# Node moments computed in place on table rows that end in a one, with eight buffers and x of twelve blocks loaded a stage early

### What is the reference?

```python
x = _layernorm(x + _L0_gnn_ref(x, edge_index, ...), axis=-1)      # 50000 x 128
# in _L1_gnn_ref:
e_aggr = sums / jnp.maximum(cnt, 1.0)                             # 50000 x 96
h = jnp.concatenate([x, e_aggr, u[batch]], axis=1)
h = h @ W1 + b1
mu = jnp.mean(h, axis=0)
var = jnp.mean((h - mu) ** 2, axis=0)
h = (h - mu) * jax.lax.rsqrt(var + BN_EPS) * gamma + beta
h = jax.nn.relu(h)
return h @ W2 + b2
```

### What was edited?

The table's rows get a 225th column that holds a one: the constant fill writes it, and the tiles that stage b scatters carry it. With that the loaded tile F of stage c has the form that the moments product wants. Stage c adds x to it in place, and H0, the memsets of its ones and ScalarE's copy of the edge means are gone. F is now free for its next load when the moments product is done. Stage c has eight buffers in place of six. The x of the first twelve blocks goes to the twelve tiles `hb`, `v` and `o` of stage d, loaded by the queue of SP at the end of stage b; so stage c loads no x for those blocks.

```diff
-def pipeline(eng, total, body, nb=NB, peel=1):
+def pipeline(eng, total, body, nb=NB, peel=1, head=1):
...
+    FW = YW + 1
...
-    ye_tab = nc.dram_tensor("y_e_by_node", [NT, YW], f32).ap()
+    ye_tab = nc.dram_tensor("y_e_by_node", [NT, FW], f32).ap()
...
+        hb, vd, o = ([sb(f"{name}_d{b}", [P, BR, D]) for b in range(NB)] for name in ("hb", "v", "o"))
+        ahead = [*hb, *vd, *o]
+        AHEAD = len(ahead)
+        x_ahead = sem("c_x_loaded_in_advance")
...
-        fill_ye = fills.enter_context(nc.sbuf_tensor("fill_ye", [P, FILL_R, YW], f32))
+        fill_ye = fills.enter_context(nc.sbuf_tensor("fill_ye", [P, FILL_R, FW], f32))
...
+                    pool.memset(fill_ye[:, :, YW:FW], 1.0)
...
-            ye = tb("ye", [P, TG, YW])
+            ye = tb("ye", [P, TG, FW])
...
                     pipeline(sp, GROUPS, body, peel=3)
+                    for k in range(AHEAD):
+                        sp.dma_start(ahead[k][:, :, :], x[k * BLK:(k + 1) * BLK, :]
+                                     .rearrange("(p r) c -> p r c", r=BR)).then_inc(x_ahead, 16)
...
+                    for b in range(NB):
+                        dve.memset(ye[b][:, :, YW:FW], 1.0)
...
-        CB = 6
+        CB = 8
+
+        def landed(n, b, f):
+
+            early = len(range(b, AHEAD, CB))
+            return 16 * f if isinstance(n, int) and n < AHEAD else 32 * f - 16 * early
...
-            F = tb("F", [P, BR, YW])
-            H0 = tb("H0", [P, BR, FW])
+            F = tb("F", [P, BR, FW])
...
                 def load(n, b, f):
                     pr, rr = size(n)
-                    wait(sp, s_done, n - CB + 1)
-                    wait(sp, e_done, n - CB + 1)
+                    if not (isinstance(n, int) and n < AHEAD):
+                        wait(sp, s_done, n - CB + 1)
+                        hold(sp)
+                        sp.dma_start(xb[b][0:pr, 0:rr, :], rows_of(x, n, D)).then_inc(blk_in[b], 16)
+                    wait(sp, m_done, n - CB + 1)
                     hold(sp)
-                    sp.dma_start(xb[b][0:pr, 0:rr, :], rows_of(x, n, D)).then_inc(blk_in[b], 16)
-                    sp.dma_start(F[b][0:pr, 0:rr, :], rows_of(ye_tab, n, YW)).then_inc(blk_in[b], 16)
+                    sp.dma_start(F[b][0:pr, 0:rr, :], rows_of(ye_tab, n, FW)).then_inc(blk_in[b], 16)
...
-                for b in range(CB):
-                    last = dve.memset(H0[b][:, :, YW:FW], 1.0)
-                last.then_inc(ones_set, 1)
...
                 def add(n, b, f):
                     pr, rr = size(n)
-                    dve.wait_ge(blk_in[b], 32 * f)
-                    wait(dve, m_done, n - CB + 1)
-                    dve.scalar_tensor_tensor(H0[b][0:pr, 0:rr, 0:D], xb[b][0:pr, 0:rr, :], 2.0,
-                                             F[b][0:pr, 0:rr, 0:D], ALU.mult, ALU.add).then_inc(s_done, 1)
+                    early = isinstance(n, int) and n < AHEAD
+                    if early:
+                        dve.wait_ge(x_ahead, 16 * AHEAD)
+                    dve.wait_ge(blk_in[b], landed(n, b, f))
+                    xn = ahead[n] if early else xb[b]
+                    y = F[b][0:pr, 0:rr, 0:D]
+                    dve.scalar_tensor_tensor(y, xn[0:pr, 0:rr, :], 2.0, y, ALU.mult, ALU.add).then_inc(s_done, 1)
...
-                def edge_part(n, b, f):
-                    pr, rr = size(n)
-                    act.wait_ge(blk_in[b], 32 * f)
-                    wait(act, m_done, n - CB + 1)
-                    act.activation(H0[b][0:pr, 0:rr, D:YW], F[b][0:pr, 0:rr, D:YW], ACT.Copy
-                                   ).then_inc(e_done, 1)
-
                 def body(t):
                     root(*t)
                     staged(UNITS, norm, t, -1, CB)
-                    edge_part(*t)
...
-                        last = pe.matmul(psG[:, 0:FW], H0[b][0:pr, j, 0:D], H0[b][0:pr, j, :], start=first,
+                        last = pe.matmul(psG[:, 0:FW], F[b][0:pr, j, 0:D], F[b][0:pr, j, :], start=first,
                                          stop=end)
```

More of the change, by code:

```diff
@@ L36, in shift @@
     return n + d, (b + d) % nb, f + (b + d) // nb
-def pipeline(eng, total, body, nb=NB, peel=1):
+def pipeline(eng, total, body, nb=NB, peel=1, head=1):
     loops = total // nb - peel
-    for n in range(nb):
+    for n in range(head * nb):
         body(unit(n, nb))
-    with eng.Fori(1, loops) as i:
+    with eng.Fori(head, loops) as i:
         for b in range(nb):
@@ L1242, in build_gnn @@
         fills.close()
-        FW = YW + 1
         def size(n):
@@ L1279, in build_gnn @@
             blk_in = sems("c_block_loaded", CB)
-            e_done = sem("c_edge_part_copied")
-            ones_set = sem("c_ones_set")
             s_done = sem("c_sum_ready")
@@ L1307, in build_gnn @@
             xd = tb("xb", [P, BR, D])
-            Fd = tb("F", [P, BR, YW])
-            hb = tb("hb", [P, BR, D])
+            Fd = tb("F", [P, BR, FW])
             hT_hi, hT_lo = tb("hT_hi", [P, BLK], 2, f32r), tb("hT_lo", [P, BLK], 2, f32r)
@@ L1313, in build_gnn @@
             aH = tb("aH", [P, 2, BLK], 2)
-            vd = tb("v", [P, BR, D])
-            o = tb("o", [P, BR, D])
             st6d = tb("st6", [P, BR, 6])
@@ L1357, in load @@
                     pr, rr = size(n)
-                    wait(sp, s_done, n - CB + 1)
-                    wait(sp, e_done, n - CB + 1)
+                    if not (isinstance(n, int) and n < AHEAD):
[3 more added lines that the diff above has]
+                    wait(sp, m_done, n - CB + 1)
                     hold(sp)
-                    sp.dma_start(xb[b][0:pr, 0:rr, :], rows_of(x, n, D)).then_inc(blk_in[b], 16)
-                    sp.dma_start(F[b][0:pr, 0:rr, :], rows_of(ye_tab, n, YW)).then_inc(blk_in[b], 16)
-                pipeline(sp, UNITS, lambda t: load(*t), CB)
+                    sp.dma_start(F[b][0:pr, 0:rr, :], rows_of(ye_tab, n, FW)).then_inc(blk_in[b], 16)
+                pipeline(sp, UNITS, lambda t: load(*t), CB, head=2)
             def c_vector(dve):
-                for b in range(CB):
-                    last = dve.memset(H0[b][:, :, YW:FW], 1.0)
-                last.then_inc(ones_set, 1)
                 for w, hi, lo in ((vx, vx_hi, vx_lo), (ve, ve_hi, ve_lo)):
@@ L1386, in stats @@
                     for j in range(rr):
-                        last = dve.bn_stats(st6[b][0:pr, j, :], H0[b][0:pr, j, 0:D])
+                        last = dve.bn_stats(st6[b][0:pr, j, :], F[b][0:pr, j, 0:D])
                     last.then_inc(small, 1)
@@ L1423, in c_vector @@
                 add(*unit(0, CB))
-                pipeline(dve, UNITS, body, CB)
+                pipeline(dve, UNITS, body, CB, head=2)
                 invert(*unit(UNITS - 1, CB))
@@ L1437, in norm @@
                     for j in range(rr):
-                        h0 = H0[b][0:pr, j, 0:D]
+                        h0 = F[b][0:pr, j, 0:D]
                         last = act.activation(h0, h0, ACT.Identity, bias=h0_s[0:pr, bass.ds(n * BR + j, 1)],
@@ L1452, in body @@
                     staged(UNITS, norm, t, -1, CB)
-                    edge_part(*t)
-                pipeline(act, UNITS, body, CB)
+                pipeline(act, UNITS, body, CB, head=2)
                 norm(*unit(UNITS - 1, CB))
             def c_tensor(pe):
-                pe.wait_ge(ones_set, 1)
                 for k in range(2):
@@ L1465, in gram @@
                     pe.wait_ge(n_done, n + 1)
-                    pe.wait_ge(e_done, n + 1)
                     for j in range(rr):
@@ L1469, in gram @@
                         end = isinstance(n, int) and n == BLOCKS
-                        last = pe.matmul(psG[:, 0:FW], H0[b][0:pr, j, 0:D], H0[b][0:pr, j, :], start=first,
+                        last = pe.matmul(psG[:, 0:FW], F[b][0:pr, j, 0:D], F[b][0:pr, j, :], start=first,
                                          stop=end)
                     last.then_inc(m_done, 1)
-                pipeline(pe, UNITS, lambda t: gram(*t), CB)
+                pipeline(pe, UNITS, lambda t: gram(*t), CB, head=2)
             def n_tensor(pe):
@@ L1543, in load @@
                     sp.dma_start(xd[b][0:pr, 0:rr, :], rows_of(x, n, D)).then_inc(d_in[b], 16)
-                    sp.dma_start(Fd[b][0:pr, 0:rr, :], rows_of(ye_tab, n, YW)).then_inc(d_in[b], 16)
+                    sp.dma_start(Fd[b][0:pr, 0:rr, :], rows_of(ye_tab, n, FW)).then_inc(d_in[b], 16)
                 pipeline(sp, UNITS, lambda t: load(*t))
```

### What did one profiled run look like?

How to read it: one execution, slowest core, us unless ns; L and a number is a source line. 1 busy time by engine, 2 the same in 40 slices (tenths; PEclk the granted TensorE clock), 3 DMA queues, 4 the chain that set the end, 5 groups by cost and what they waited for, 6 DMA issues and landing times. The chain is left out here.

```text
span 1589.3 us, 36764 instructions
## 1 busy us (share of the span) xinstructions
PE 1287.1 (81%) x8875; PEld 1173.2 (74%) x8875; DVE 1264.9 (80%) x4841; ACT 1111.9 (70%) x3108; POOL 704.1 (44%) x693
## 2 busy tenths in 40 slices
PE   0677677377777777877738888899999999999998
PEld 0555455367777777766627666799999999999997
DVE  5788888466766767766549999889999999999997
ACT  0565555377777777744529999868787888878887
POOL 5777777467777777777710000012212222221221
PEclk9855655588888888887759999999999999999999
DMA  3899988444444444433159999744444445445441
GB/s 85 293 328 320 306 307 308 133 130 136 136 134 133 139 132 136 134 115 113 68 223 355 348 342 345 283 145 170 181 177 176 172 177 185 167 181 177 176 173 55
DMA packets 187587, 309.82 MB, mean 195 GB/s; under 512 B 50796, under 2 KB 119118, under 8 KB 184572
## 3 DMA queue, kind: packets, MB, share of 16 engines
q1 hardware_dynamic: 152835, 239.29, 43.8%
q0 software_dynamic: 21952, 43.39, 9.0%
q10 hardware_dynamic: 12749, 26.56, 4.4%
HBM read 207.81 MB, written 106.36 MB: 198 GB/s over the span
## 5 line engine op out<-in xcount | busy, mean ns | idle before, releaser
L1552 POOL TENSOR_TENSOR hb_d<-F_d,c_bc 128x640 f32<-128x640 f32 (+1 forms) x79 | 121.6, 1539 | 645.3 <-DVE F_d L1667 645.3
L581 POOL DMA_INDIRECT xg_b<-x_by_slot,idx_b x196 | 187.5, 956 | 85.3 <-issue 63.3
L1612 ACT ACTIVATE aH_d<-psH_d,bn_shift,bn_scale 128x320 f32<-128x320 f32 x314 | 181.5, 613 | 60.7 <-ACT o_d L1635 37.7
L593 POOL DMA_INDIRECT y_e_by_node<-ye_b,pidx_b x196 | 195.6, 998 | 63.0 <-issue 61.5
L1470 PE MATMUL psO_d<-H_c 128*128 128x225 f32 (+1 forms) x782 | 171.2, 366 | 43.8 <-ACT H_c L1439 43.8
L581 POOL DMA_INDIRECT xg_a<-in_x,idx_a x180 | 178.2, 990 | 61.0 <-issue 48.5
L1470 PEld LDWEIGHTS psO_d<-H_c 128*128 128x128 f32 (+1 forms) x782 | 143.7, 191 | 71.1 <-ACT H_c L1439 69.7
L1593 PE MATMUL psO_d<-v,aH_d 128*128 128x128 f32 x1564 | 193.8, 279 | 1.1 <-ACT aH_d L1612 1.1
L1593 PEld LDWEIGHTS psO_d<-v,aH_d 128*128 128x128 f32 x1564 | 189.0, 191 | 1.6 <-issue 1.2
L1635 ACT ACTIVATE o_d<-v_d,nmr_d,r_d 128x128 f32<-128x128 f32 x391 | 159.3, 482 | 40.6 <-DVE nmr_d L1709 40.6
L1439 ACT ACTIVATE H_c<-H_c,h_s,h_r 128x128 f32<-128x128 f32 x391 | 158.6, 481 | 0.0
(11 more groups left out here) (236 smaller groups left out, 3749.5 us busy)
## 6 DMA issues: line engine op xcount, KB each, us to landing
y_e_by_node<-fill_ye SPq DMA_DIRECT2D x23, 1904.0 KB
F_c<-y_e_by_node SPq DMA_DIRECT2D x78, 560.0 KB, 4.5
F_d<-y_e_by_node SPq DMA_DIRECT2D x78, 560.0 KB, 3.8
xb_c<-in_x SPq DMA_DIRECT2D x78, 320.0 KB, 3.3
xb_d<-in_x SPq DMA_DIRECT2D x78, 320.0 KB, 2.8
out<-o_d ACTq DMA_DIRECT2D x78, 320.0 KB, 2.2
x_by_slot<-x_a SPq DMA_DIRECT2D x49, 256.0 KB, 3.3
x1r_b<-x_by_slot SPq DMA_DIRECT2D x49, 256.0 KB
```

The lines of the kernel that those rows point to most:

```text
L581: pool.indirect_dma_start(rows[b][:, j, :], None, table, bass.IndirectOffsetOnAxis(ap=idx[b][:, j:j + 1], axis=0)).then_inc(gat[b], 16)
L593: pool.indirect_dma_start(table, bass.IndirectOffsetOnAxis(ap=idx[b][:, j:j + 1], axis=0), rows[b][:, j, :], None, bounds_check=top, oob_i ...
L1552: pool.tensor_tensor(hb[b][0:pr, 0:rr, :], Fd[b][0:pr, 0:rr, 0:D], bc(c2_bc[0:pr, :], pr, rr), ALU.add).then_inc(hb_done, 1)
L1612: act.activation(aH[b % 2][:, k, cols], psH[k][:, 0:w], ACT.Relu, bias=bn_shift[:, k:k + 1], scale=bn_scale[:, k:k + 1]).then_inc(a_done, 1)
```

### How fast was the old version?

| what | before |
|---|---|
| median of 3 runs | 1588.4 us (1588.0 to 1588.41) |
| profiled execution, its own time | 1591.06 us |
| its span | 1589.3 us |
| busy share of the span: PE, DVE, ACT, POOL | 81%, 80%, 70%, 44% |
| first load of stage c issued | at 812.5 us of the span |
| last moments product of stage c | ends at about 1028.9 us |
| one load of stage c: table rows, x | 560 KB, 320 KB |
| share of the chain that ended last: PE, DVE, ACT | 34%, 8%, 2% |

### What was predicted before the run?

The prediction took ScalarE with its copy to bound stage c, VectorE next. Its terms, 13 + 3 + 1 - 1, gave 16 us off 1588.4, so 1572.5 us, with a range of 1567 to 1584 us.

### What happened to the run time?

The edit hardly moved the run time (-0.31%).

| | before | after |
|---|---|---|
| median, runs side by side | 1589.57 us (17 runs, 1586.83 to 1594.37) | 1586.04 us (17 runs, 1580.56 to 1588.61) |
| profiled execution, its own time | 1591.06 us | 1580.56 us |
| span of the profile | 1589.3 us | 1578.8 us |
| stage c, first load issued to last moments product | 812.5 to 1028.9: 216.4 us | 810.8 to 1018.6: 207.8 us |
| last moments product to the end | 560.4 us | 560.2 us |

The ratio is 0.9969, with a 95% interval from 0.9959 to 0.9979: the kernel is 4.9 us faster (3.3 to 6.5). The two medians by themselves lie 3.5 us apart, inside that interval. The forecast was 16 us and 1572.5 us.

A forecast was written before the change was run, and what follows sets the result against it.

The forecast's parts named there:

- ScalarE sets the pace: Stage c: ScalarE, busy 147.31 of 150 us at 2.63 us a block, bounds it; its copy takes 0.59 us a block.
- VectorE's 2.44 to 2.47 us a block: Stage c: with the copy gone, VectorE is next to set the pace, at 2.44 to 2.47 us a block.
- Its work per block does not change: Stage c: VectorE does the same work per block after the change, so 2.44 to 2.47 us is expected.
- 72 blocks gain 12 to 14 us: Stage c past its first five or six blocks: some 72 blocks gain 0.17 to 0.19 us each.
- The start of the stage, 3 us: Start of stage c: with x present only 560 KB a block must land, less than VectorE's pace; about 3 us gained.
- ScalarE no longer lags at the end, 1 us: End of stage c: ScalarE is no longer behind there, which gives about 1 us.
- The transfers follow: Stage c: transfers keep up at 880 KB in 2.45 us, 368 GB/s; the stage's start moved 415.
- 1 us for the early loads in stage b: End of stage b: early x loads, 3.8 MB or 11 us, fall where transfers are light; 1 us of cost allowed.
- Stage d stays: Stage d: bound by TensorE, so its time does not change.
- Wide rows: Fill and stage c loads: 900-byte rows slow table transfers, 5% on both ending near 1600 us; chance of slower 0.08.

### Why was the prediction wrong?

The change made the kernel 4.9 us faster (3.3 to 6.5), where 16 us was forecast. The main cause: in the kernel before, the copy of the edge means on ScalarE was not what held stage c at 2.61 us a block. VectorE in its hardware loop needed that time too. With the copy alone taken out, the pace stayed at 2.62 us, the end of stage c got 1.3 us shorter, and the kernel 2.1 us faster (0.2 to 3.8). In the kernel after, 48 of 79 blocks still run in a loop, at 2.58 us each. With stage c of the kernel after written out, the pace fell to 2.44 us, stage c went from 207.8 to 201.8 us, and the kernel gained 4.5 us more.

Step by step (a sum is VectorE's 2x + y of one block, and a turn is one pass of the hardware loop, with six blocks in the kernel before and eight in the kernel after):

- **ScalarE sets the pace (the step that failed).** It was read from a busy share of 98% and no idle time ahead of its norms. The share was true, but ScalarE could have gone faster: 2.51 us a block, as the kernel before with stage c written out shows, and 2.57 us at most in the old loop, where it waited 2.1 of 120 us for VectorE. (The forecast's 2.63 came from 57 whole blocks counted in 150 us; the pace was 2.61.) VectorE needed 2.53 us a block, 0.12 us more in one block of each turn and 0.40 us more at the turn, 2.61 us in all. Two engines stood within 2 to 4% of each other, and the slower one was the one with idle time. The chain of waits of the kernel before (the chain of work that ended last, followed back) named VectorE's statistics block after block, up to 993 us, and ScalarE only in the last turn of the loop and the blocks written out behind it; that was the sign, and the prediction did not use it.
- **VectorE's 2.44 to 2.47 us a block (mis-sized for most blocks).** 2.44 came from blocks written out ahead of the loop, and 2.47 from busy time. Neither holds the loop's cost, which is charged to no engine: it shows as entries of VectorE's sequencer and as issue. With a loop turn of eight blocks it was 2.58 us. The Trainium skill, Advanced Engine Details and Errata, section Control Flow Timing, gives about 51 ns for a plain branch and 108 ns for one with a compare. The trace shows two entries of 0.06 us for the line of the loop, of the size of the first figure, with 0.29 to 0.32 us of issue around them, so the branch is the smaller part of a turn's 0.40 us.
- **Its work per block does not change.** Right: the sum in place took 784 ns, as before.
- **72 blocks gain 12 to 14 us.** What came instead was 5.1 us from the third sum to the last. The paces give nearly that: before, 66 blocks ran in the loop at 2.61 us, 172.5 us; after, 48 do at 2.58 us and 18 more are written out at 2.44 us, 167.8 us: 4.7 us. An estimate from the same rows divides it: 18 blocks outside the loop, 0.09 us each, 1.6 us; 6 turns at 0.43 us for 11 at 0.40 us, 1.8 us; and the pause of 0.12 us in each old turn, which also went when only the rows were made wider, 1.3 us. So more than half of this part came from eight buffers and a longer head, which shorten the looped part. No run had eight buffers and the copy together; by estimate, at 2.51 against 2.44 us, the copy could have cost its 31 written-out blocks 2.2 us at most.
- **The start of the stage, 3 us.** Mis-sized a little: it gained 2.2 us. From the first load to the second block's statistics it took 6.9 us, after 9.1 us. Without the early loads stage c was 2.7 us longer. In the kernel's time this gain was not visible: 1586.03 us without them, 1586.04 us with them.
- **ScalarE no longer lags at the end, 1 us.** Right: from the last sum to the last moments product it took 7.79 us after 9.04, and 7.78 us when the copy alone was taken out.
- **The transfers follow.** Right: 376 GB/s with stage c written out, at a share of 1.01.
- **1 us for the early loads in stage b.** Loads alone, added to the old kernel, cost 1.0 us, with an interval from -0.8 to +2.9 us. The longest wait for a scatter grew, 5.8 to 7.8 us against 3.2 to 4.2 us, but the sum of these waits did not. The allowance is neither confirmed nor refuted.
- **Stage d stays.** Right: from the last moments product to the end it took 560.2 us after 560.4.
- **Wide rows.** They were kept as the way to a slower kernel and left out of the likeliest sum. Alone they cost 1.9 us (0.2 to 3.5), although stage c got 1.5 us shorter with them; outside stage c that is about 3.4 us. The Trainium skill, DMA: Bandwidth & Descriptors, section How a descriptor splits into AXI transactions, says that a descriptor which does not start on a multiple of 256 bytes fetches bytes that it does not use. Rows of 900 bytes seldom start on one, rows of 896 bytes every second time. The larger share of DMA time (44.5% after 43.8 to 44.0%, for 0.25% more bytes) agrees with that, but no run here varied the alignment by itself.

The parts add up: stage c -8.6 us in the traces, wide rows outside it +3.4 us, early loads outside it +1.2 us (1.0 us, and stage c 0.3 us shorter), together about -4 us, within the measured 3.3 to 6.5. The last two terms are uncertain by about 2 us each, so the sum is consistent rather than proven.

### What carries over to other kernels?

A busy share near one does not name the pacer: take from the chain of waits which engine's instructions follow each other block after block, and ask what the second engine needs with its loop code counted. A period read from unrolled blocks at a stage's start or end is not the period of the loop between them. Here, where the pacing engine runs short instructions, writing all 79 blocks out gained 7.5 us (5.3 to 9.9) on the old kernel by itself, and the whole change gained 4.9 us (3.3 to 6.5).

### What did the runs show of the hardware?

- The same VectorE instructions took 2.44 us a block written out and 2.52 to 2.53 us in a hardware loop, plus 0.40 to 0.43 us at each turn. An engine can be the pacer while it is shown idle for 4 to 6% of the time (141.01 and 143.86 busy of 150 us).
- A DMA share of 0.96 to 0.99 did not mark a limit: the same loads ran at 345, 359 and 376 GB/s in three kernels as their consumer got faster, at shares of 0.96, 0.99 and 1.01, and at 415 GB/s while buffers were filled.
- A later landing was no sign of slower transfers: the loads of the same 560 KB landed after 4.5 us in the kernel before and after 4.8 us when only ScalarE's copy was taken out, with the pace of the stage unchanged (2.61 and 2.62 us a block).
